# Pipelining half of an image pair's tokens per loop turn instead of a whole pair

**Profiler page.** One profiled execution on the slowest core, in us unless ns is written; L12 is line 12 of the kernel. 1 busy time (PEld: TensorE's weight loads), 2 busy tenths in 40 slices (PEclk: granted clock), 3 DMA queues, 4 the chain that ended last, 5 costly groups with the idle time before them and its releaser, 6 DMA issues.

```text
span 2942.7 us, 33353 instructions
## 1 busy us (share of the span) xinstructions
PE 2424.7 (82%) x10390; PEld 1571.9 (53%) x10424; DVE 2364.8 (80%) x3124; ACT 1345.3 (46%) x2326; POOL 2117.7 (72%) x2052
## 2 busy tenths in 40 slices
PE   3578888788888878888887888888788888888787
PEld 3455555555555555555555555555555555555533
DVE  4878888788888878888887888889788888978641
ACT  2335444453544445354444535444453544444463
POOL 3777777777777777777777777777777777777500
PEclk7899999899999999999999999999999999989999
DMA  4333333434333343434334343333434343333300
GB/s 139 108 118 115 109 117 93 125 107 123 114 115 117 91 124 107 125 112 118 116 92 122 108 124 112 118 118 93 122 107 123 112 117 117 92 110 93 90 0 14
DMA packets 139081, 314.66 MB, mean 107 GB/s; under 512 B 68896, under 2 KB 69152, under 8 KB 134816
## 3 DMA queue, kind: packets, MB, share of 16 engines
q0 software_dynamic: 98304, 268.57, 31.6%
q1 hardware_dynamic: 40736, 45.58, 4.7%
HBM read 305.62 MB, written 8.40 MB: 107 GB/s over the span
## 4 chain that ended last, share of the span: by engine, by line
POOL 69%; issue 21%; PE 4%; DVE 2%; ACT 2%; DMA 1%; POOLq 0%; SPq 0%; DVEq 0%; ACTq 0%
POOL gathered L453 69%; PE work_ps L468 1%; PE work_ps L606 1%; PE work_ps L613 1%; DVE weighed L1025 1%; DMA gathered<-pixels,index 1%; PE points_ps L516 0%; DMA s_sb<-shape_vectors 0%; ACT rm L730 0%; PE work_ps L576 0%; ACT rm L732 0%; POOLq L448 0%; PE work_ps L607 0%; POOLq L450 0%; ACT wide L769 0%
## 5 line engine op out<-in xcount | busy, mean ns | idle before, releaser
L453 POOL DMA_INDIRECT gathered<-pixels,index x2048 | 2117.5, 1034 | 659.6 <-issue 621.7
L1025 DVE TENSOR_TENSOR weighed<-gathered,mix 128x1024 f32<-128x1024 f32 x512 | 601.4, 1216 | 323.6 <-DMA gathered<-pixels,index 317.7
L516 PE MATMUL points_ps<-c_sb,weighed 128*128 128x128 f32 x4096 | 575.5, 301 | 289.8 <-DVE weighed L1025 289.8
L516 PEld LDWEIGHTS points_ps<-c_sb,weighed 128*128 128x128 f32 x4096 | 527.1, 157 | 401.6 <-DVE weighed L1025 355.8
L704 ACT ACTIVATE sampled_t<-points_ps 128x512 f32<-128x512 f32 x256 | 153.2, 598 | 806.1 <-PE points_ps L516 805.1
L528 PE MATMUL kv_ps<-kv_sb,sampled_t 128*128 128x256 f32 x2048 | 468.4, 382 | 6.9 <-DVE products L1053 6.3
L528 PEld LDWEIGHTS kv_ps<-kv_sb,sampled_t 128*128 128x128 f32 x2048 | 385.4, 191 | 89.2 <-issue 22.0
L606 PE MATMUL work_ps<-nm,w_sb 128*128 128x512 f32 x544 | 292.1, 620 | 33.1 <-DVE xm L1188 30.3
L468 PE MATMUL work_ps<-hn,w_sb 128*128 128x512 f32 x544 | 269.1, 620 | 16.8 <-DVE hn L1077 13.1
L832 ACT ACTIVATE moe_hidden<-work_ps,v_sb 128x512 f32<-128x512 f32 x272 | 186.7, 687 | 162.2 <-PE work_ps L607 144.9
L1060 DVE TENSOR_REDUCE scores<-products 128x128 f32<-128x1024 f32 x128 | 246.2, 1923 | 0.0
(11 more groups left out here) (168 smaller groups left out, 3033.6 us busy)
## 6 DMA issues: line engine op xcount, KB each, us to landing
grid_px<-grid SPq DMA_DIRECT2D x32, 1024.0 KB, 5.6
gathered<-pixels,index POOLq DMA_INDIRECT x2048, 2.8
out<-rm SPq DMA_DIRECT2D x32, 256.0 KB
w_sb<-weights SPq DMA_DIRECT2D x1, 2176.0 KB, 7.7
moe_hidden<-consts SPq DMA_DIRECT2D x1, 512.0 KB, 8.3
attended<-cls SPq DMA_DIRECT2D x1, 512.0 KB, 11.9
c_sb<-consts SPq DMA_DIRECT2D x1, 192.0 KB, 8.4
s_sb<-shape_vectors SPq DMA_DIRECT2D x1, 96.0 KB, 8.6
```

Of the source, the lines that this page charges most:

```text
L453: pool.indirect_dma_start(gathered[:, n % RING, k * PATCH:(k + 1) * PATCH], None, pixels, bass.IndirectOffsetOnAxis(ap=index[:, n // TILES ...
L516: mm = pe.matmul(points_ps[:, j * P:(j + 1) * P], weighed[:, n % 2, at:at + 2 * C], ident, is_transpose=True, start=(q == 0), stop=(q == 3))
L1025: ins = dve.tensor_tensor(to[:, :, :, e, :], g[:, :, e, :, :], wt[:, :, e, :].unsqueeze(3).broadcast_to([P, HEADS // 2, 4, C]), ALU.mult)
```

**Old kernel.**

| quantity | value |
|---|---|
| time, median of three | 2945.35 us |
| the profiled execution's own time | 2944.64 us |
| span of that execution in the profile | 2942.7 us |
| GpSimd busy | 2117.7 us (72%) |
| TensorE matmul busy | 2424.7 us (82%) |
| VectorE busy | 2364.8 us (80%) |
| ScalarE busy | 1345.3 us (46%) |
| chain of waits: GpSimd / issue | 69% / 21% of the span |
| GpSimd waits for the first indices | 36.0 us, once |
| VectorE busy in 571 to 742 us, one pair | 145.16 of 171 us |

**Reference program.**

```python
queries = q_feat @ W_q.T                      # q_feat: the image sampled at the token's own grid point
h = gelu(layer_norm(q_feat @ W_o1 + b_o1, ln_g, ln_b))
off = (h @ W_o2 + b_o2).reshape(B, Nq, NHEAD, 2) * OFFSET_SCALE
sampled = bilinear_sample(feature_map, ref[:, :, None, :] + off * scale)
out = attention(queries, sampled @ W_k.T, sampled @ W_v.T)        # per token, over its 8 points
# mixer, a cls token ahead of the 1024
h = _ln(x, g1, b1); k = h @ Wk; v = h @ Wv; sr = sigmoid(h @ Wr)
y = _wkv(spatial_decay / Tlen, spatial_first / Tlen, k, v)        # a scan along the tokens
x = x + sr * y @ Wo
h2 = _ln(x, g2, b2)
x = x + sigmoid(h2 @ Wr_ffn) * (square(relu(h2 @ Wk_ffn)) @ Wv_ffn)
# experts: argmax of the router picks one W1, W2 of 32 per token
```

**Change tried.** The unit of a loop turn becomes 512 tokens of both images, 8 tiles and 16 slots; the loop has 28 turns where it had 13, with two turns before it and four after it. One set of slot tables serves all turns; those of the last turns are gone. The mixer's buffers are 512 wide instead of 1024, and each operation that worked on 1024 columns is made twice per pair, on 512. The mixer's three states are carried from the first half to the second (`states`, `first_states`), constants that differ between the halves are swapped by three copies in each turn (`turning`), queries get a second buffer, the output a buffer of its own, and a spare use of a PSUM bank keeps the count of uses even. The diff, cut to its core:

```diff
-PAIR_TILES = 2 * TILES
+STEP_TILES = TILES
+STEP_T = TILES // 2
...
-SLOTS = 4 * (2 * TILES) // 2
+SLOTS = 2 * STEP_TILES
...
-    (0, 1, ["in0"]), (1, 2, ["cenm0", "cenm1"]), (2, 1, ["cena0"]), (2, 2, ["varm0", "varm1"]), (2, 1, ["vara0"]),
...
+    (0, 2, ["cenm"]), (1, 2, ["varm"]), (2, "q", ["qt0", "qt1"]), (3, 2, ["route"]), (3, "q", ["qo0", "qo1"]),
+    (4, 1, ["in"]), (5, 1, ["cena"]), (5, 2, ["one"]), (5, 1, ["vara"]), (6, 2, ["mu0", "mu1"]),
+    (6, 1, ["k", "v", "r"]), (7, 2, ["mu2", "mu3"]), (8, 2, ["mu4", "mu5"]), (9, 2, ["mu6", "mu7"]),
+    (9, "q", ["ht"]), (10, 2, ["md"]), (11, 1, ["wo"]), (11, 1, ["cenf"]), (12, 2, ["out"]), (12, 1, ["varf"]),
+    (13, 1, ["gate"]), (13, 1, ["up0", "up1"]), (14, 1, ["up2", "up3"]), (14, "q", ["of"]), (15, 1, ["dn"]),
+    (15, "all", ["spare"]),
...
+    "grid_corners": 1, "moe_input": 2, "take_logits": 4, "choose": 4, "features": 5, "mix_input": 6, "commit_first": 6,
+    "normalised": 7, "running_max": 7, "running_sums": 8, "gelu": 8, "mixed_sums": 9, "mixed_exponent": 10,
+    "mixed": 10, "add_mix": 11, "add_moe": 11, "ffn_input": 12, "gate_exponent": 14, "commit_second": 14,
+    "add_ffn": 15, "sampling_points": 15, "turn": 15,
...
-COMMIT_AT = (18, 2)
-LAST_SCHEDULE = [
...
-    pairs = images // 2
-    first_looped, last_looped = 2, pairs - 2
+    halves = images
+    first_looped, last_looped = 2, halves - 3
...
-        attended = sb("attended", [P, TILES, 2, C])
+        attended = sb("attended", [P, STEP_T, 2, C])
-        queries = sb("queries", [P, 2, TILES, C])
+        queries = sb("queries", [P, STEP_TILES, C])
+        next_queries = sb("next_queries", [P, STEP_TILES, C])
+        turning = sb("turning", [P, 3, TURN])
-        index = sb("index", [P, 2, TILES * HEADS], I32)
+        index = sb("index", [P, STEP_T, 2, HEADS], I32)
-        xc = sb("xc", [P, NQ])
+        xc = sb("xc", [P, HALF])
-        wide = sb("wide", [P, 4, NQ])
+        wide = sb("wide", [P, 4, HALF])
+        states = sb("states", [P, 3, HALF + 1])
+        first_states = sb("first_states", [P, 3])
+        out_sb = sb("out_sb", [P, HALF])
-        mix = ctx.enter_context(nc.psum_tensor("mix", [P, 2, TILES, HEADS, 4], F32))
+        mix = ctx.enter_context(nc.psum_tensor("mix", [P, STEP_TILES, HEADS, 4], F32))
...
+                for b in range(2):
+                    sp.dma_start(grid_px[:, :, :].rearrange("p (t b) n -> p t b n", b=2)[:, :, b, :],
+                                 grid[2 * pair + b, :, h * STEP_T * PATCH:(h + 1) * STEP_T * PATCH].rearrange(
+                                     "p (t n) -> p t n", n=PATCH)).then_inc(grid_loaded.sem, 16)
...
+                for n in range(STEP_TILES):
+                    if n % STEP_T == 0:
+                        pool.wait_ge(index_ready.sem, index_ready.at(s, n // STEP_T + 1))
+                    pool.wait_ge(weighted.sem, weighted.at(s, n - RING + 1))
 
...
+            def skip_bank(s):
+                k, before = bank_of(s, "all", "spare")
+                pe.wait_ge(bank_read[k].sem, before)
+                pe.sem_inc(bank_full[k].sem, 1)
+                pe.sem_inc(bank_read[k].sem, 1)
...
+            def keep_queries(s):
+                for h in range(2):
+                    was_read(act, s, "q", f"qo{h}")
+                act.wait_ge(queries_ready.sem, queries_ready.at(s + 1, 1))
+                after(mark(act.activation(next_queries[:, :, :], qo_tmp[:, :, 0:C], ACT.Copy)))
...
+            def turn(s):
+                step(dve.tensor_copy(turning[:, 2, :], turning[:, 0, :]))
+                step(dve.tensor_copy(turning[:, 0, :], turning[:, 1, :]))
+                step(dve.tensor_copy(turning[:, 1, :], turning[:, 2, :]))
...
+            def commit_points(g, k):
+                tiles = slice(2 * k, 2 * (k + 1))
+                for b in range(2):
+                    rows_of = corner[:, :, 0].rearrange("p (t b n) -> p t b n", t=STEP_T, b=2)[:, tiles, b, :]
+                    ins = dve.tensor_scalar(index[:, tiles, b, :], rows_of, image_base[:, b:b + 1], None, ALU.add)
+                ins.then_inc(index_ready.sem, 1)
+                dve.wait_ge(weighted.sem, weighted.at(g - 1, STEP_T * (k + 1)))
...
+            def next_images(s):
+                dve.wait_ge(index_ready.sem, index_ready.at(s + 1, 2))
+                mark(dve.tensor_scalar(image_base[:, :], image_base[:, :], turning[:, 0, T_STEP:T_STEP + 1], None, ALU.add))
...
+                initial = states[:, :, 0:1]
+                step(dve.tensor_scalar(initial, states[:, :, HALF:HALF + 1], turning[:, 0, T_LATER:T_LATER + 1], None,
+                                       ALU.mult))
+                step(dve.scalar_tensor_tensor(initial, first_states[:, :].unsqueeze(2), turning[:, 0, T_FIRST:T_FIRST + 1],
+                                              initial, ALU.mult, ALU.add))
+                step(dve.tensor_tensor_scan(state_o[:, 1:HALF + 1], decay[:, 0:1].broadcast_to([P, HALF]), xc[:, :],
...
+                    step(dve.tensor_copy(first_states[:, :], states[:, :, 1]))
```

More of the change, by code:

```diff
@@ L114, in work_uses @@
 def work_uses(schedule, parts):
-    names = [(part, name) for _, part, group in schedule if part in parts for name in group]
+    names = [(part, name) for _, part, group in schedule if part in parts or part == "all" for name in group]
+    assert len(names) % 2 == 0 or len(parts) < 3
     return {key: n for n, key in enumerate(names)}, len(names)
@@ new lines, in vit_kernel, with parts_of @@
+    first_looped, last_looped = 2, halves - 3
+    all_parts = (1, 2, "q")
+    position, per_step = {}, {}
+    for kind in (("q",), (1, "q"), all_parts, (1, 2), (2,)):
+        position[kind], per_step[kind] = work_uses(SCHEDULE, kind)
+    def parts_of(s):
+        if not isinstance(s, int):
+            return all_parts
+        if s < 0:
+            return ("q",)
+        parts = ((1,) if s <= halves else ()) + ((2,) if s > 0 else ())
+        return parts + (("q",) if s < halves - 2 else ())
@@ L187, in bank_of, with uses_before @@
+    def uses_before(s):
+        if not isinstance(s, int):
+            return (s - first_looped) * per_step[all_parts] + uses_before(first_looped)
+        return sum(per_step[parts_of(x)] for x in range(-2, s))
+    def bank_of(s, part, name):
+        n = position[parts_of(s)][(part, name)]
+        if isinstance(s, int):
+            n += uses_before(s)
             return n % 2, n // 2
-        before = (it - first_looped) * (per_iteration[all_parts, False] // 2) + uses_before(first_looped) // 2
@@ L283, in vit_kernel @@
[L283 to L286, removed]
-        grid_loaded = signal("grid_loaded", 32)
[L288 to L293, removed]
+        slot_gathered = [signal(f"slot_gathered{k}", STEP_TILES // RING * HEADS * 16) for k in range(RING)]
@@ L359, in was_read, with all_steps, samples_in, stages @@
             eng.wait_ge(bank_read[k].sem, before + 1)
-        def all_iterations(eng, iteration, steps=None):
-            def turn(it):
+        def all_steps(eng, one_step, steps=None):
+            def turn(s):
                 if steps:
                     steps.restart(eng)
-                iteration(it)
-            for it in range(first_looped):
-                turn(it)
+                one_step(s)
+            for s in range(first_looped):
+                turn(s)
             if steps:
                 steps.restart(eng)
-            with eng.Fori(first_looped, last_looped + 1) as it:
-                iteration(it)
+            with eng.Fori(first_looped, last_looped + 1) as s:
+                one_step(s)
                 if steps:
                     steps.restart(eng)
-            for it in range(last_looped + 1, pairs + 2):
-                turn(it)
-        def samples_in(it):
-            return not isinstance(it, int) or it < pairs
-        def stages(it, j):
-            return [(part, names) for slot, part, names in (LAST_SCHEDULE if is_last(it) else SCHEDULE)
-                    if slot == j and part in parts_of(it)]
+            for s in range(last_looped + 1, halves + 2):
+                turn(s)
+        def samples_in(s):
+            return not isinstance(s, int) or s < halves
+        def stages(s, j):
+            return [(part, names) for slot, part, names in SCHEDULE
+                    if slot == j and (part in parts_of(s) or part == "all")]
         @block.sync
@@ L407, in store, with load_grid @@
-            def store(it):
-                for h in range(2):
-                    was_read(sp, it, 2, f"out{h}")
-                    sp.sem_inc(halves_done.sem, 1)
-                if isinstance(it, int) and it == 1:
+            def load_grid(s, pair, h):
+                if not isinstance(s, int) or s > -2:
+                    was_read(sp, s - 1, "q", "qt1")
+                sp.sem_inc(grid_requested.sem, 1)
+                for b in range(2):
+                    sp.dma_start(grid_px[:, :, :].rearrange("p (t b) n -> p t b n", b=2)[:, :, b, :],
```

(137 more changed lines are left out.)

823 lines of the change are left out of this document (352 added, 471 removed), and 18 rows, old and new, of tables (LAST_SCHEDULE, SCHEDULE).

**Outcome.** Change in run time: +18.5%.

The kernel became slower: 3490.59 us (median of eight runs, 3488.47 to 3491.29) against 2946.38 us for the kernel before beside it. The ratio is 1.1846, with a 95% interval of 1.1833 to 1.1859; 544 us were added.

What follows compares the result with a forecast made beforehand. GpSimd's issuing of gathers was taken to bound the kernel from first gather to last; 2945 - 70 (tail) + 3 (start) - 15 (shorter scans) + 10 (ring running dry) = 2873 us, range 2820 to 2925 us.

Steps and rivals of the forecast that it cites:

- The middle keeps its length, as GpSimd's gathers set the pace.: First gather to last: 2048 unchanged gathers, issue included, take 2739 us and set the pace, so this stretch stays as long.
- VectorE has 20 us of slack per pair, and the added waits now and then run the ring dry: plus 10 us.: In the middle, fixed costs and doubled mixer waits eat most of VectorE's slack; the four-tile ring sometimes empties: plus 10 us.
- The opposite way: Mixer chain in 12 slots: waits exceed slack by 3 us per half turn, 2970 us; slower by over 0.2%: chance 0.11.
- The tail shrinks from 165 to 95 us.: After the last gather: two stages carry 512 tokens instead of 1024, work halves but not the dependence chain: minus 70 us.
- Shorter scans hold gathers for less: minus 15 us.: In the middle: of about 170 us of gather stretching under VectorE's instructions, shorter scans and products save 15 us.
- VectorE gains 6 us of fixed costs per pair: On VectorE in the middle: roughly 6 us of added fixed costs per pair, taken out of its 20 us of slack.
- The start gains 3 us: Before the first gather: a few added copies lengthen the start of 36 us by 3 us.

**Why the prediction was wrong.**

The prediction was 2873 us, 72 us faster than before; 3490.59 us were measured, 544 us slower. Step by step:

- **"The middle keeps its length, as GpSimd's gathers set the pace."** This is the step that failed. From the first gather to the last it took 2740 us before (36.5 to 2776.6) and 3292 us after (37.6 to 3329.3): 552 us more. The gathers themselves took 95 us less; GpSimd waited 664.4 us for VectorE to free tiles of the ring, against 1.8 us before.
- **"VectorE has 20 us of slack per pair, and the added waits now and then run the ring dry: plus 10 us."** This is the mis-sized term. The slack was real: 317.7 us of waiting for pixels, about 10 us per half turn. VectorE's waits for anything else rose from 205 us (523.1 - 317.7) to 973 us (981.1 - 7.9), by 24 us per half turn, and its work by 2.7 us (88 us in 32). That is some 17 us beyond the slack, 32 times, where plus 10 us in all had been put.
- **The opposite way was named with the right mechanism**: the mixer chain must fit into 12 slots, about 64 us, and VectorE's waits in it exceed the slack. It was given 3 us per half turn where about 17 us came, and 2970 us in place of 3490. It should have been the main forecast. The trace of before gave a warning. With no sampling beside it, part 1 of a whole pair took 96 us in the tail (2789.6 to 2885.8), by tables of its own and with experts' products in between; in the loop it had 32 slots, or 171 us (a tile's gathers took 10.70 us, 2740 / 256, a slot half of that): 56%. For half a pair that chain had to come out between 48 us, if all of it halved, and 96 us, if none did, against 64 us of room. In the tail of the kernel after it took 56 us (3394.3 to 3450.1), 87% of the room: half the tokens did not mean half the chain. Beside this chain, each slot holds its share of sampling, weighing and attention on the same engines.
- **"The tail shrinks from 165 to 95 us."** Its two stages did shrink, from 96 and 57 us to 66 and 39 us, 105 us together. But the tail was 160 us, since VectorE, now the slower one, needed 55 us after the last gather to finish the turn before; that took 13 us when the gathers set the pace. A tail counted from the last gather is only that short while the gathers are the bottleneck.
- **"Shorter scans hold gathers for less: minus 15 us."** Right in direction and too small: the gathers went from 2117.5 to 2022.3 us, 95 us less, on an engine that no longer set the pace.
- **"VectorE gains 6 us of fixed costs per pair"**: 88 us in 16 pairs, 5.5 us. "The start gains 3 us": the first gather came 1 us later.
- **TensorE's clock** had no term. It fell from 0.929 to 0.892 granted, and stood at 0.50 behind a pause of TensorE of 6.50 us (looked at in one half turn), where 16 matmuls of the sampling took 3.68 us instead of 1.96 us. TensorE's busy time rose by 56 us.

The main cause of the 544 us: a half turn packs the mixer's and the feed-forward's dependent steps into 12 slots, with most consumers on VectorE in the slot of their producer, or the next, so that in each of 32 half turns VectorE stops for about 30 us (973 us in all) and holds up the ring of gathers. The experiments show it so. Cutting the feed-forward loose from the mixer, with every instruction left in place, changed nothing (3489.18 us); with the same instructions spread over the freed slots the kernel took 3075.47 us, 414 us less, and VectorE's waits fell by 403 us (978.6 to 575.6). Leaving out five VectorE instructions that the change had added, three copies of constants and two that set up the states, returned 62 us. Starvation by late index commits is excluded by the trace: GpSimd's waits for indices are one of 37.1 us at the start. TensorE's lower clock is a second link of the same chain: it fell while TensorE waited for VectorE, and lengthened VectorE's next wait. Its share is only estimated, at 2.6 us of the 7.6 us stop at the mixer's output; no run holds the clock while the slots change.

Two corrections to this picture came from the runs. First, the spread was only reached with the dependence cut. Three other orders that kept it (the key/value projection behind a slot's other products, the experts' down projection two slots later, and the tables rearranged) took 3421 to 3515 us; whether some untried order comes near 3075 us with all dependences kept isn't known. Second, waits are not terms that can be subtracted one by one. Moving the experts' down projection, 7 us of TensorE's work, away from the mixer's output product cut the wait for that product by 77 us, but the key/value projections, now run at the low clock, took 78 us more, and the kernel became 25 us slower. What is left open: the last 126 us between the spread kernel and the kernel before. Moving its three worst consumers a slot further, which also put the mixer's output product and its addition into one slot, made it 3275.05 us, so it isn't shown whether better tables or the half unit's own price account for them.

The Trainium skill, in "Perfetto Trace Analysis", section "Optimization Strategy", advises to take the engine that counts, find the gaps between its slices, and see which semaphore ended them. In the trace of before GpSimd had almost no gap of that kind (1.8 us in all behind VectorE); in the trace of after it has 664.4 us of them, and following them leads to VectorE, whose own gaps end at the mixer's steps. The traces agree with the advice. The change of unit had moved the pace to another engine, so the gaps to be sized beforehand were VectorE's.

**What to carry to other kernels.**

Halving the unit of a software pipeline halves the room of each stage's dependence chain, but the waits along it are paid per turn, not per token: compare the chain's length with little beside it (a tail without sampling comes near that) with the slots it gets, before and after. With engines in fixed orders, the slack to be compared is that of the engine which waits in the chain, here 10 us per half turn, not that of the bottleneck. And when one wait is removed, ask which consumer is reached earlier by it: its operand may not be there either. Look at the granted clock too: a pause of TensorE can make the products behind it take twice as long, as the key/value projection did here (6.45 us for 3.62 us).

**What the runs showed of the hardware.**

A gather's instruction on GpSimd takes 0.95 us undisturbed and is held while certain VectorE instructions run. From the timeline of the kernel after:

```profile
1665.02 1.28 DVE L1090 TENSOR_TENSOR_SCAN states<-wide,states 128x512 f32<-128x512 f32 x1
1665.32 1.73 POOL L420 DMA_INDIRECT gathered<-pixels,index  x1 [0.30 <-issue]
```

The gather began 0.30 us after the scan and ended 0.75 us after the scan's end. Under the scan of half length it took 1.73 us; in the kernel before, one under a 128x1024 scan took 1.88 us. A plain product or sum of two operands in SBUF holds it as well, if it is long: in the kernel before, three gathers from 641.89 us on took 1.47, 1.97 and 1.97 us under back-to-back 128x1024 instructions of 1.22 us each, while one at 648.21 us, under a 128x1024 product with one operand in PSUM, took 0.95 us. Under the same steps in 512 columns, in the kernel after, the gathers at 1671.11, 1672.45 and 1673.70 us took 1.03, 0.95 and 0.95 us. Over all 2048 gathers, the time above 0.95 us each was 172 us before (2117.5 - 1945.6), 77 us after (2022.3), and 101 us (2046.1) with the feed-forward cut loose and the slots spread, where VectorE was as busy as before (79% against 80% of the span). At nearly equal load, then, the holding was some 40% smaller with 512-column instructions; the slots differ between the two kernels as well, so the length's share alone isn't isolated. The Trainium skill, in "SBUF — State Buffer", section "Who interferes with whom", says that VectorE and GpSimd share a pair of SBUF ports under an exclusive lock, and that a VectorE instruction with two SBUF inputs contends with a GpSimd instruction that reads SBUF. The trace agrees: the gathers were held under instructions with two SBUF operands, and the one under the product with a PSUM operand was not.

TensorE's granted clock took two values, 1.00 (2.4 GHz) and 0.50 (1.2 GHz). In the kernel after it was at 0.50 from 1673 to 1682 us, after TensorE had last worked at 1670.2 us, and back at 1.00 from 1683 us, with TensorE at work again since 1676.7 us. Sixteen matmuls of the sampling took 3.68 us at the low level and 1.96 us at the high one.
